# Reordering the third attention, slicing the key loads of the first, and scaled rows in PSUM

## The diff under test

In the third attention a step of TensorE now turns the rows of pair k, turns the weights of pair k-2, forms the scores of pair k-1 and then the outputs of pair k-2; ScalarE and VectorE follow the same order, the turned rows get a second buffer (xt4), and all three loops are unrolled. The staging of keys for tiles 4 to 10 is placed in slices between the weight loads. The scaled rows of the memory stage lie in PSUM (banks 2 and 3). The statistics are aggregated straight into mv, without the buffer mv2 and its copy, and VectorE's loops of the fourth attention and of the mixing stage are unrolled.

```diff
-        yg = (o_n, tmp[:, 1])
+        xt4 = (xt, work[:, 5120:5632].rearrange("p (s j n) -> p s j n", s=2, j=2))
+        yg = [ps[:, 2 + i, :].rearrange("p (s d) -> p s d", s=2) for i in range(2)]
@@ SyncE
             stage_attention(sp, 0, 0, KR)
-            load_ctx(2)
-            load_ctx(3)
             sp.dma_start(wgu_raw, ...)
             sp.dma_start(wdn_raw, ...)
+            stage_attention(sp, 0, 4, 6)
+            load_ctx(2)
+            stage_attention(sp, 0, 6, 7)
+            load_ctx(3)
+            stage_attention(sp, 0, 7, 8)
             for dst, name in ((wgu_t, "wgu_t"), (wdn_t[0], "wdn_t0"), (wdn_t[1], "wdn_t1")):
                 sp.dma_start(dst, a[name]).then_inc(sem("load.wt"), 16)
+            stage_attention(sp, 0, 8, 9)
             sp.dma_start(bias_src[:, :], a["bias"]).then_inc(sem("load.bias"), 16)
...
+            stage_attention(sp, 0, 9, 10)
             sp.dma_start(mask_u8, a["mask"]).then_inc(sem("load.mask"), 16)
...
-            stage_attention(sp, 0, KR, NT)
+            stage_attention(sp, 0, 10, NT)
@@ VectorE, statistics
                 for u in range(2):
-                    dve.bn_aggr(mv2[:, u], st6[:, u]).then_inc(sem("bn.aggr"), 1)
-                keep_stats(L, t)
+                    dve.bn_aggr(mv[:, t + u, :], st6[:, u]).then_inc(sem("stats"), 1)
@@ VectorE, third attention
+            for k in range(NT // 2 + 2):
+                if k + 1 < NT // 2:
+                    norm_x(4, 2 * k + 2)
+                if k >= 2:
+                    weights_l2(k - 2)
+                if 1 <= k <= NT // 2:
+                    maxima_l2(k - 1)
+                if k >= 2:
+                    out_l2(k - 2)
@@ ScalarE, third attention
+            for k in range(NT // 2 + 2):
+                if k < NT // 2:
+                    rows_l2(k)
+                if k >= 2:
+                    evac_l2(k - 2)
+                if 1 <= k <= NT // 2:
+                    exp_l2(k - 1)
@@ TensorE, third attention
-            tile_pairs(pe, attention2, peel=2)
-            attend_l2(NT - 2)
+            def turn_l2(k):
+                for u in range(2):
+                    pe.wait_ge(sem("l2.exped"), 2 * k + u + 1)
+                    wait(pe, sem("l2.evac"), 2 * k + u - 1)
+                    pe.transpose(bank(2 + u, P), p_l2[:, u], ident[:, :]).then_inc(sem("l2.tr"), 1)
+
+            def scores_l2(k):
+                for u in range(2):
+                    t = 2 * k + u
+                    pe.wait_ge(sem("front.out"), FRONT[4] + t + 1)
+                    wait(pe, sem("l2.exped"), t - 1)
+                    mm(bank(u, P), ones3[0:1, :], mask_bf[0:1, t, :], start=True, stop=False)
+                    for j in range(2):
+                        op = mm(bank(u, P), xt4[k % 2][:, u, j, :], ctx_cols[:, t, j, :], start=False, stop=(j == 1))
+                    op.then_inc(sem("main4"), 1)
+
+            def values_l2(k):
+                for u in range(2):
+                    if k == 0:
+                        pe.wait_ge(sem("resid3"), NT)
+                    pe.wait_ge(sem("l2.evac"), 2 * k + u + 1)
+                    wait(pe, sem("resid4"), 2 * k + u - 1)
+                    mm(bank(4 + u, D), pt_l2[:, u], ctx_rows[:, 2 * k + u, :], start=True, stop=True
+                       ).then_inc(sem("l2.pv"), 1)
+
+            for k in range(NT // 2 + 2):
+                if k < NT // 2:
+                    for u in range(2):
+                        front(4, 2 * k + u, u, lambda u: pe.wait_ge(sem("front.out"), FRONT[3] + NT))
+                if k >= 2:
+                    turn_l2(k - 2)
+                if 1 <= k <= NT // 2:
+                    scores_l2(k - 1)
+                if k >= 2:
+                    values_l2(k - 2)
```

More of the change, by code:

```diff
@@ L135, in build @@
         st6 = sb("st6", [P, 2, 6])
-        mv2 = sb("mv2", [P, 2, 2])
         mv = sb("mv", [P, NT, 2])
@@ L928, in _, with evac_l2, exp_l2, rows_l2 @@
             tile_pairs(act, front_ring(3))
-            def evac_l2(t):
+            def evac_l2(k):
                 for u in range(2):
-                    act.wait_ge(sem("l2.tr"), t + u + 1)
-                    wait(act, sem("l2.pv"), t + u - 1)
+                    act.wait_ge(sem("l2.tr"), 2 * k + u + 1)
+                    wait(act, sem("l2.pv"), 2 * k + u - 1)
                     act.activation(pt_l2[:, u], bank(2 + u, P), ACT.Copy).then_inc(sem("l2.evac"), 1)
[L937 to L940, removed]
+            def exp_l2(k):
                 for u in range(2):
-                    act.wait_ge(sem("l2.bias"), t + u + 1)
+                    act.wait_ge(sem("l2.bias"), 2 * k + u + 1)
+                    wait(act, sem("l2.tr"), 2 * k + u - 1)
                     act.activation(p_l2[:, u], bank(u, P), ACT.Exp, scale=D ** -0.5, bias=sc_l2[:, u, 1:2],
                                    accum_out=sc_l2[:, u, 2:3]).then_inc(sem("l2.exped"), 1)
-            tile_pairs(act, attention2, peel=2)
-            evac_l2(NT - 2)
+            def rows_l2(k):
+                for u in range(2):
+                    act.wait_ge(sem("front.tr"), FRONT[4] + 2 * k + u + 1)
+                    wait(act, sem("main4"), 2 * k + u - 3)
+                    act.activation(xt4[k % 2][:, u], bank(TP + u, D).rearrange("p (j n) -> p j n", j=2),
+                                   ACT.Copy).then_inc(sem("front.out"), 1)
+            for k in range(NT // 2 + 2):
[5 more added lines that the diff above has]
+                    exp_l2(k - 1)
             def route_in(L, after):
@@ L1074, in seq @@
                 dve.wait_ge(sem("dve.self"), ns[0])
-            def keep_stats(L, t):
-                dve.wait_ge(sem("bn.aggr"), NT * (L - 1) + t + 2)
-                dve.tensor_copy(mv[:, bass.ds(t, 2), :], mv2[:, :, :]).then_inc(sem("stats"), 2)
             def norm_x(L, t):
@@ L1264, in body @@
                         tile_stats(1 if A == 0 else 7, t0 - 2, sem(f"resid{L}"))
[L1265 to L1269, removed]
+                for t0 in range(0, NT, 2):
+                    body(t0, t0 == 0, t0 == NT - 2)
                 add_out(NT - 2, 0)
@@ L1393, in _ @@
                         dve.wait_ge(sem("bn"), 3 * NT + t + u - 1)
-                        dve.bn_aggr(mv2[:, u], st6[:, u]).then_inc(sem("bn.aggr"), 1)
+                        dve.bn_aggr(mv[:, t - 2 + u, :], st6[:, u]).then_inc(sem("stats"), 1)
                 if t < NT:
@@ L1399, in _ @@
                                                  ).then_inc(sem("mem.scaled"), 1)
-                if t:
-                    keep_stats(3, t - 2)
             norm_x(3, 0)
@@ L1414, in mixing, with weights_l2 @@
                 tile_stats(4, t, sem("resid3"))
-            tile_pairs(dve, mixing)
-            def out_l2(t):
+            for t in range(0, NT, 2):
+                mixing(t, t == 0, t == NT - 2)
+            def weights_l2(k):
                 for u in range(2):
-                    dve.wait_ge(sem("l2.exped"), t + u + 1)
+                    dve.wait_ge(sem("l2.exped"), 2 * k + u + 1)
                     dve.reciprocal(sc_l2[:, u, 3:4], sc_l2[:, u, 2:3]).then_inc(sem("l2.recip"), 1)
                 for u in range(2):
-                    dve.wait_ge(sem("l2.recip"), t + u + 1)
-                    dve.tensor_tensor(rc_l2[:, u:u + 1], sc_l2[:, u, 3:4], valid[:, bass.ds(t + u, 1)],
+                    dve.wait_ge(sem("l2.recip"), 2 * k + u + 1)
+                    dve.tensor_tensor(rc_l2[:, u:u + 1], sc_l2[:, u, 3:4], valid[:, 2 * k + u:2 * k + u + 1],
@@ L1425, in out_l2, with maxima_l2 @@
                                       ALU.mult).then_inc(sem("l2.gate"), 1)
+            def maxima_l2(k):
                 for u in range(2):
[L1427 to L1438, removed]
+                    dve.wait_ge(sem("main4"), 2 * k + u + 1)
@@ L1439, in attention2, with out_l2 @@
                     dve.tensor_reduce(sc_l2[:, u, 0:1], bank(u, P), AX.X, ALU.max).then_inc(sem("l2.max"), 1)
                 for u in range(2):
-                    dve.wait_ge(sem("l2.max"), t + u + 1)
+                    dve.wait_ge(sem("l2.max"), 2 * k + u + 1)
                     dve.tensor_scalar(sc_l2[:, u, 1:2], sc_l2[:, u, 0:1], -(D ** -0.5), None, ALU.mult
                                       ).then_inc(sem("l2.bias"), 1)
-            tile_pairs(dve, attention2)
-            out_l2(NT - 2)
+            def out_l2(k):
+                for u in range(2):
+                    dve.wait_ge(sem("l2.gate"), 2 * k + u + 1)
+                    dve.wait_ge(sem("l2.pv"), 2 * k + u + 1)
+                    add_gated(4, 2 * k + u, bank(4 + u, D), rc_l2[:, u:u + 1])
+                tile_stats(5, 2 * k, sem("resid4"))
@@ L1937, in _ @@
             pe.wait_ge(sem("mask.add"), 1)
-            def attend_l2(t, first=False):
+            def turn_l2(k):
                 for u in range(2):
-                    pe.wait_ge(sem("l2.exped"), t + u + 1)
-                    wait(pe, sem("l2.evac"), t + u - 1)
```

(6 more changed lines are left out.)

## What the kernel has to compute

```python
# first attention: 16 heads of 16, causal, each tile of x against its tile of ctx
s = where(causal, -inf, q @ k.T * 16 ** -0.5);  x += tanh(g0) * (softmax(s) @ v)
# memory stage (second attention): summary is one row per tile
y = layernorm(x) + summary
x += tanh(g1) * ((y - mean(y)) / sqrt(var(y) + eps) * gamma + beta)
# third attention: one head of 256, 128 keys per tile
s = where(mask, layernorm(x) @ ctx.T / 16, -1e30)
x += tanh(g2) * where(any(mask), softmax(s) @ ctx, 0)
```

## Where the time went without the edit

| what | value |
|---|---|
| time, three runs | 956.62 us median (954.14 to 960.34) |
| profiled execution | 952.04 us, span 950.2 us |
| TensorE, VectorE, ScalarE busy | 83%, 64%, 44% of the span |
| chain that ended last, by engine | PE 53%, DVE 16%, issue 8%, SPq 6% |
| memory stage, one pair (between line 1369 starts at 317.25 and 322.03 us) | 4.78 us |
| third attention, one pair (between line 1943 starts at 381.28 and 388.17 us) | 6.89 us |

### Profiler output for the unedited kernel

The page is one execution under the profiler, slowest core; times in us unless marked ns, Lnnn a source line. Parts: engine busy times, 40 slices in busy tenths (PEclk is TensorE's granted clock), DMA queues, the critical chain, the costliest instruction groups (busy, mean ns, idle before and its releaser), DMA issues.

```text
span 950.2 us, 16486 instructions
## 1 busy us (share of the span) xinstructions
PE 784.2 (83%) x4525; PEld 504.5 (53%) x4525; DVE 609.7 (64%) x1445; ACT 422.2 (44%) x921; POOL 356.2 (37%) x619
## 2 busy tenths in 40 slices
PE   3939997887884188988989988899996989999980
PEld 2415554444442055667668856566664745666650
DVE  5729997678876967558232246488885776444445
ACT  3516665557771012323137747566664223333320
POOL 5000263345556523026837756100002583233330
PEclk9969999989995588555999997899999599999995
DMA  6461307999108880032535536100003122222217
GB/s 198 158 222 24 85 18 228 301 297 314 31 1 335 284 246 1 0 135 99 160 103 156 153 106 208 26 19 20 19 4 133 51 86 82 65 83 87 84 38 265
DMA packets 90650, 116.98 MB, mean 123 GB/s; under 512 B 12437, under 2 KB 81208, under 8 KB 89290
## 3 DMA queue, kind: packets, MB, share of 16 engines
q1 hardware_dynamic: 83802, 99.14, 34.2%
q0 software_dynamic: 6768, 16.86, 5.0%
HBM read 55.03 MB, written 58.43 MB: 119 GB/s over the span
## 4 chain that ended last, share of the span: by engine, by line
PE 53%; DVE 16%; issue 8%; SPq 6%; POOL 6%; ACT 6%; DMA 4%; DVEq 0%; ACTq 0%; POOLq 0%
PE ps L2153 9%; PE ps L2173 5%; PE ps L1739 4%; PE ps L1729 4%; PE ps L2044 4%; POOL x_rows L582 3%; SPq L386 3%; PE ps L1750 2%; PE ps L2062 2%; PE ps L1932 2%; PE ps L2002 2%; PE ps L2037 2%; PE ps L1775 2%; PE ps L2120 2%; PE ps L1949 2%
## 5 line engine op out<-in xcount | busy, mean ns | idle before, releaser
L812 ACT ACTIVATE probs_t<-ps 128x1024 f32<-128x1024 f32 x64 | 65.5, 1024 | 73.7 <-PE ps L1739 73.7
L1202 DVE TENSOR_REDUCE row_max<-ps 128x8 f32<-128x1024 f32 x64 | 77.8, 1215 | 19.2 <-PE ps L1729 17.2
L1208 DVE TENSOR_TENSOR work<-ps,row_max 128x1024 f32<-128x1024 f32 x64 | 77.5, 1211 | 2.3
L1596 DVE TENSOR_TENSOR ctx_cols<-ps,ctx_rows 128x512 f32<-128x512 f32 x54 | 37.3, 691 | 59.5 <-PE ps L2153 59.4
L1058 ACT ACTIVATE ctx_cols<-ctx_cols 128x256 f32<-128x256 f32 x54 | 22.5, 417 | 117.0 <-DVE ctx_cols L1596 111.6
L1739 PE MATMUL ps<-ident,work 128*128 128x128 f32 x512 | 70.0, 280 | 2.4 <-ACT work L806 2.1
L2153 PE MATMUL ps<-early,xt 128*128 x152 | 71.5, 593 | 0.0
L623 POOL DMA_INDIRECT y_rows<-ctx_cols,w2d x38 | 37.3, 981 | 81.5 <-DMA y_rows<-ctx_cols,w2d 45.2
L1739 PEld LDWEIGHTS ps<-ident,work 128*128 128x128 f32 x512 | 56.7, 142 | 17.4 <-ACT work L806 12.0
L2173 PE MATMUL ps<-early,ctx_cols 128*128 (+1 forms) x216 | 55.9, 381 | 5.6 <-ACT ctx_cols L1063 5.6
L2173 PEld LDWEIGHTS ps<-early,ctx_cols 128*128 128x128 f32 x216 | 40.6, 190 | 34.7 <-issue 24.6
(11 more groups left out here) (328 smaller groups left out, 1976.9 us busy)
## 6 DMA issues: line engine op xcount, KB each, us to landing
x_rows<-pad_row SPq DMA_DIRECT2D x1, 17415.0 KB, 67.6
work<-x_rows SPq DMA_DIRECT2D x77, 129.0 KB
x_rows<-pad_row SPq DMA_DIRECT2D x1, 7740.0 KB, 35.2
x_rows<-pad_row SPq DMA_DIRECT2D x1, 7611.0 KB, 92.8
early<-in_w3st SPq DMA_DIRECT2D x8, 512.0 KB
work<-y_rows SPq DMA_DIRECT2D x16, 256.0 KB, 2.9
early<-y_rows SPq DMA_DIRECT2D x8, 512.0 KB, 7.5
late<-in_w2u SPq DMA_DIRECT2D x1, 2304.0 KB, 10.2
```

The source lines that it names most:

```text
L812: act.activation(probs_t[:, :, :], ps[:, 4:6, :], ACT.Copy).then_inc(sem("att.evac"), 1)
L1202: dve.tensor_reduce(row_max[:, u, 8 * c:8 * c + 8], scores(c), AX.X, ALU.max).then_inc(sem("att.max"), 1)
L1208: dve.tensor_tensor(probs[:, u, c, :].rearrange("p (h k) -> p h k", k=P), scores(c), row_max[:, u, 8 * c:8 * c + 8].unsqueeze(2).to_broadc ...
L1596: dve.tensor_tensor(s3[:, i % 2], bank(i % 2), b_up[:, e], ALU.add).then_inc(sem("m3.sum"), 1)
```

## On the chip

Run time went down by 4.8%.

The changed kernel takes 909.92 us (median of four runs, 907.69 to 912.46) against 955.38 us (median of four, 954.01 to 960.34) for the kernel before: a ratio of 0.9516, with a 95% interval of 0.9472 to 0.956. That is 45.5 us less. The two profiled executions differ by 40.9 us in span (950.2 and 909.3 us); the one of before (952.04 us) was faster than each of those four runs, the one of after was the slowest of its four (912.46 us).

A forecast was written before the change was run, and what follows sets the result against it. TensorE was taken to set the pace almost everywhere, VectorE the memory stage. First attention 15, memory stage 6.4, copies in long attentions 2 and third attention 8 sum to 31 us: 956.6 becomes about 925 us, range 908 to 940.

The forecast's parts named there:

- The clock in the third attention: Third attention: if denser TensorE work keeps the clock at full, the gain is 12 us or more; counted as 2 us.
- the filled waits at half clock: Third attention: new order fills TensorE's waits for evacuated weights and exponentials, 7 us less one more filling step: 6 us.
- the forecast's 0.9 us: Third attention: estimated gain per pair from the new order, against 6.9 us a pair at a granted clock of 0.53.
- VectorE's bound: Third attention: if the clock stays at full, VectorE bounds a pair at some 5 us.
- The first attention: First attention: tile 4's 16.4 us key wait and some 2 us restart go, tile 11 waits about 4 us; net 15 us.
- The memory stage: Memory stage, set by VectorE: final addition reading PSUM saves 5.4 us, dropped statistics copies 1 us.
- the copies in the two long attentions: Two long attentions: dropping the statistics copies saves perhaps 2 us.
- The way to the other side: Keys between weight loads: late from tile 8 on, waits drop the clock, weight quantization waits; kernel ends near 960 us.

## Afterwards

### Why the gain was 45 us and not 31

The forecast was 925 us, 31 us less, within 908 to 940 us; the kernel takes 909.9 us, 45.5 us less and only 2 us inside the range's lower end. The main cause of the outcome is the third attention, where TensorE's scores now stand before its outputs and its clock came back to full: its stage fell from 57.1 to 38.7 us in the traces, 18.4 of the 40.9 us between them. The forecast had 8 us for it, so 10.4 of the 14.5 us that it missed lie there. With the old order of that stage put back the changed kernel took 928.6 us; with the new order alone the kernel before took 934.5 us instead of 955.5 us.

**The clock in the third attention (the step that failed).** The forecast counted 6 us for the filled waits at half clock, and only 2 us more for the case that the denser work would keep the clock at full, to which it gave "12 us or more". That case came in the traced execution of each of the three kernels that have the new order of products, and the stage began at 343.9, 363.8 and 365.8 us in them. In the changed kernel TensorE's granted clock fell to half (1.2 of 2.4 GHz) at about 348 us, behind a stretch in which TensorE was busy 1.0 of 2 us. Then TensorE worked almost without a pause, and at about 358 us the clock was full and stayed so. In the kernel before TensorE paused for ScalarE in each step, and the clock stayed at half from about 375 us on. That such pauses let the full clock fall was shown by filling them: with seven products a pair that nothing reads, the old order kept the full clock through the stage, which lost 8.5 us (57.1 to 48.6 us; kernel 947.9 against 955.5 us). The Trainium skill (TensorE: Matmul & The Clock Gate, "What's actually happening") says that the clock is set "based on how busy the PE has been recently". These traces agree in kind: with only the key loads moved, the clock was full for a time in the old order and fell while TensorE was busy 2.2 to 2.3 of 4 us, and it stayed full where the added products had TensorE busy 2.9 to 3.9 of 4 us. What keeps a step at half clock is less well shown: the pauses left there are short, 0.16 and 0.26 us a step, and in that same kernel the clock came back once in spite of them.

**What the order does and what the clock does.** The steps measured per pair are:

| order | half clock | full clock |
|---|---|---|
| old | 6.89 us | 5.6 us |
| new, statistics copied | 5.72 us | 3.99 us |
| new, as changed | 5.72 us | 3.64 us |

The order alone is worth 1.2 us a pair at half clock, and the forecast's 0.9 us was near. At full clock it is worth more, 1.6 us, since there the old order waits for the exponentials up to 1.4 us. The two gains are more than their sum. The order at half clock (1.2 us) and the clock in the old order (1.3 us) would make 2.5 us a pair, but both together took off 2.9 us, and 3.25 us with the copies gone as well. The kernels with the new order also have unrolled loops for TensorE and ScalarE, and no run separates these.

**VectorE's bound (mis-sized).** The forecast said VectorE would bound a pair at "some 5 us" at full clock. The profile before held the better number: 20.8 us busy in 35 us is 4.1 us for a pair of 6.89 us, the statistics copy included. With the copy VectorE does set the pace, at 3.99 us: it is busy 3.58 of 4 us there, and the profile's chain through such a step is VectorE's alone. Without the copy a step takes 3.64 us. There VectorE is busy 3.71 and TensorE 3.8 to 3.9 of 4 us and the chain runs through both, so VectorE is no longer the one bound. The copy costs only where VectorE sets the pace: at half clock the new order takes 5.72 us with it and without it, and with the old order put back and the copies gone, the stage took 58.3 us.

**The first attention (right in its mechanism, a little high).** The forecast took away a wait of 16.4 us and 2 us of slow restart, and gave back 4 us for the keys of tile 11; that makes 14.4 us, and it counted 15. The wait went, and the new wait was 4.88 us. Left out were that the new wait too is followed by a slow restart, of 2.3 us, and that the kernel before already waited 1.01 us for tile 11. So 12.9 us came in the trace, and with the sliced loads alone the kernel took 943.1 us, 12.4 us less than the kernel before beside it (955.5 us).

**The memory stage (right).** The forecast was 5.4 us for the addition that reads PSUM and 1 us for the copies; the stage lost 6.5 us. The addition went from 867 and 764 ns to 476 ns, and with that alone a pair went from 4.78 to 4.00 us and the stage lost 5.6 us. GpSimd's two additions beside it went from 1.59 to 1.40 us as well. The Trainium skill (SBUF — State Buffer, "SBUF: two separate sides") says that VectorE and GpSimd share a pair of SBUF ports under an exclusive lock, and that a VectorE operation with two SBUF inputs takes it against a GpSimd operation that reads SBUF. Both engines' gains agree with that, and so does the kernel before: in its last pair, where GpSimd has no addition left, two of VectorE's additions took 0.94 us with both inputs in SBUF, against 1.63 us beside GpSimd's. So it was the company of GpSimd that made them slow, and not SBUF itself.

**The rest.** 2 us was forecast for the copies in the two long attentions. In the trace 2.4 us came behind the third attention in all, and what it is was not taken apart. The other 4.6 us between the traces' 40.9 us and the medians' 45.5 us come from which executions were traced: the one of before was faster than its median, the one of after slower.

**The way to the other side** was that keys issued between weight loads would come late for every tile from 8 on. Only tile 11 came late by more than 0.3 us.

### What to carry to other kernels

Where the granted clock is at half in a stage that waits a little in every step, price a denser order at both clocks: read from rows the step at half clock, and what the busiest other engine would allow at full clock (its busy time per step), and give the second a real chance. Here swapping two groups of products, so that one covers the wait of the other, was enough, and with the statistics still copied one more pair in flight brought nothing. When a wait is moved rather than removed, count the slow restart behind the new one too.

### What the runs showed that was not expected

- The old order is not bound to half clock. With only the key loads moved, the full clock came back in it for 13 us (about 382 to 395.5 us) and left again. What brought it back there is open: TensorE's pauses were the same 0.16 us before each turned pair of weights as in the steps that stayed at half.
- Seven products more per pair made the kernel 0.8% faster (ratio 0.9917, 0.9891 to 0.9944), since they held the clock and lay in waits.
- Writing the scaled rows to PSUM instead of SBUF cost VectorE 9 to 14 ns (473 against 464 and 459 ns), while the addition that reads them there took 290 to 390 ns less than beside GpSimd's additions with the rows in SBUF.
